# Attention's division by logarithm, exponential and a Newton step, and both residuals added on TensorE

**Profiler page.** One profiled execution on the slowest core, in us unless ns is written; L12 is line 12 of the kernel. 1 busy time (PEld: TensorE's weight loads), 2 busy tenths in 40 slices (PEclk: granted clock), 3 DMA queues, 4 the chain that ended last, 5 costly groups with the idle time before them and its releaser, 6 DMA issues. The chain is left out here.

```text
span 1618.7 us, 53235 instructions
## 1 busy us (share of the span) xinstructions
PE 1502.7 (93%) x20960; PEld 1325.7 (82%) x20960; DVE 1556.8 (96%) x5996; ACT 1088.4 (67%) x2964; POOL 417.2 (26%) x359
## 2 busy tenths in 40 slices
PE   2999999999999999999999999999999998989997
PEld 1788888988888888888788888788887887878887
DVE  5999999999999999999999999999999999999994
ACT  5567867766876678676758766686777755555641
POOL 3011223323222421243213324212422142211001
PEclk8999999999999999999999999999999999999999
DMA  5111101111101111011110111101111001111011
GB/s 182 28 28 28 28 4 27 29 28 28 28 2 28 28 35 28 2 35 28 34 28 4 33 28 34 28 5 32 28 34 34 22 15 34 34 35 34 12 29 37
DMA packets 26154, 48.51 MB, mean 30 GB/s; under 512 B 4528, under 2 KB 5680, under 8 KB 25776
## 3 DMA queue, kind: packets, MB, share of 16 engines
q1 hardware_dynamic: 25904, 45.11, 10.7%
HBM read 7.34 MB, written 4.19 MB: 7 GB/s over the span
## 5 line engine op out<-in xcount | busy, mean ns | idle before, releaser
L522 PE MATMUL acc<-upw,sg 128*128 128x128 f32 x4096 | 484.6, 277 | 0.0
L522 PEld LDWEIGHTS acc<-upw,sg 128*128 128x128 f32 x4096 | 470.0, 192 | 2.6
L604 ACT ACTIVATE sg<-stream 128x512 f32<-128x512 f32 x512 | 305.9, 598 | 171.5 <-PE stream L489 147.0
L487 PE MATMUL stream<-xs,down 128*128 128x128 f16 x2048 | 353.6, 220 | 36.7 <-ACT flipped L751 15.5
L488 PE MATMUL stream<-xs,down 128*128 128x128 f16 x2048 | 353.2, 220 | 0.0
L489 PE MATMUL stream<-xs,down 128*128 128x128 f16 x2048 | 353.1, 220 | 0.0
L1138 DVE TENSOR_TENSOR sg<-sg,gate 128x1024 f32<-128x1024 f32 x256 | 304.8, 1206 | 26.1 <-PE gate L511 26.1
L511 PEld LDWEIGHTS gate<-vbd,hot_b 128*128 128x128 f16 x8192 | 258.8, 99 | 63.0 <-DMA vbd<-vw 43.9
L511 PE MATMUL gate<-vbd,hot_b 128*128 128x64 f16 x8192 | 270.0, 194 | 37.0 <-DMA vbd<-vw 27.1
L1128 DVE TENSOR_TENSOR hot_b<-iota_b,b 128x4096 f16<-128x4096 f16 x128 | 301.2, 2373 | 0.0
L487 PEld LDWEIGHTS stream<-xs,down 128*128 128x128 f16 x2048 | 201.7, 98 | 56.8 <-ACT flipped L751 22.3
(11 more groups left out here) (141 smaller groups left out, 2626.6 us busy)
## 6 DMA issues: line engine op xcount, KB each, us to landing
vbd<-vw SPq DMA_DIRECT2D x128, 192.0 KB, 3.6
vbd<-vw SPq DMA_DIRECT2D x128, 64.0 KB, 2.0
out<-x_all SPq DMA_DIRECT2D x16, 256.0 KB, 2.1
x_all<-x SPq DMA_DIRECT2D x1, 3584.0 KB, 12.6
sg<-down_t SPq DMA_DIRECT2D x1, 1024.0 KB, 6.7
x_all<-x SPq DMA_DIRECT2D x1, 512.0 KB, 3.5
sg<-w_gu_t SPq DMA_DIRECT2D x1, 256.0 KB, 4.3
w_qkv<-w_qkv_t SPq DMA_DIRECT2D x1, 192.0 KB, 3.8
```

Of the source, the lines that this page charges most:

```text
L487: pe.matmul(o, down[:, 0, e], xs[:, odd, 0, tok], start=True, stop=False)
L522: pe.matmul(acc[:, t, :], sg[:, t % 2, a, :], upw[:, a, :], start=(a == 0), stop=False)
L604: act.activation(sg[:, t % 2, 4 * j:4 * j + 4, :].rearrange("p a t -> p (a t)"), bank(f"down {t}", m, j), ACT.Silu).then_inc(dn_out, 1)
```

**Timings so far.**

| what | value |
|---|---|
| median of three runs | 1621.17 us (1618.44 to 1621.31) |
| profiled execution, own time | 1620.48 us |
| profiled execution, span | 1618.7 us |
| TensorE matmul (PE) | 1502.7 us, 93% |
| TensorE weight load (PEld) | 1325.7 us, 82% |
| VectorE (DVE) | 1556.8 us, 96% |
| ScalarE (ACT) | 1088.4 us, 67% |
| GpSimd (POOL) | 417.2 us, 26% |

**Task.**

```python
def ffn(h):                                   # 4 heads, 8 of 2048 experts each
    scores, experts = two_stage_top_k(h)
    ew = silu(h . down[experts]) * softmax(scores)
    return silu(h @ w_gate.T) * (h @ w_up.T) @ w_down.T + sum(ew * up[experts])

def attn(x):
    q, k, v = split(rms_norm(x) @ w_qkv.T)
    q, k = rms_norm(q), rms_norm(k)
    w = exp(k)
    kv, w = cumsum(w * v, axis=1), cumsum(w, axis=1)
    y = sigmoid(q) * kv / (w + 1e-6)
    u, g = split(y @ w_swiglu.T)
    return x + (u * silu(g)) @ w_out.T

x = x + 0.5 * ffn(layernorm(x))
x = x + attn(layernorm(x))
x = x + 0.5 * ffn(layernorm(x))
```

**Change tried.** The divisor's reciprocal becomes exp(-ln(d)) on ScalarE with a Newton step: GpSimd multiplies divisor and numerator by the seed r, and VectorE forms (d r - 2)(-v r), v having been stored negated. The scales of q and k get the same treatment in place of a power on GpSimd. The residuals are summed in PSUM by a product with the unit matrix, and ScalarE copies the sum to `x_all`; the factor 0.5 goes into the weights once. Attention has six stages instead of five, in groups of four blocks over six slots. The two parts of `vw` are made by one instruction instead of two.

```diff
-            begin = m + m // 2 + 1
-            divide = begin + 5 if m % 2 and m < NB - 1 else begin + 4
-            mix_slots += [[begin, begin + 1, begin + 2, divide, divide + 1]]
+            begin = 6 * (m // 4) + m % 4 + 1
+            mix_slots += [[begin, begin + 1, begin + 2, begin + 4, begin + 5, begin + 6]]
...
             def mix_out(m):
                 pe.wait_ge(h_d, m + 1)
+                pe.wait_ge(xs_d, TPB * m + TPB)
...
-                    mm = pe.matmul(o[:, tok], s_gate[:, tok], w_o[:], start=True, stop=True)
+                    pe.matmul(o[:, tok], s_gate[:, tok], w_o[:], start=True, stop=False)
+                    mm = pe.matmul(o[:, tok], ident[:], x_all[:, m * TPB + t, :], start=False, stop=True)
...
             def experts_up(n, t, odd):
...
+                pe.matmul(acc[:, t, :], ident[:], x_all[:, order[n][1] * TPB + t, :], start=False, stop=False)
...
             def take_residual(n):
                 act.wait_ge(up_mm, 4 * n + 4)
-                act.wait_ge(xlo_d, min(n + 3, SLOTS))
-                act.activation(tail[:], flat(acc[:]), ACT.Copy, scale=0.5).then_inc(acc_out, 1)
+                act.copy(flat(x_all[:, rows_of(order[n][1]), :]), flat(acc[:])).then_inc(res_d, 1)
...
+            def take_mix(m):
+                act.wait_ge(o_mm, m + 1)
+                act.copy(flat(x_all[:, rows_of(m), :]), bank("o", m)).then_inc(mix_d, 1)
...
                     act.activation(wexp[:], wexp[:], ACT.Exp).then_inc(exp_d, 1)
                     for m in mixed(n, 1):
+                        scale_seeds(m)
+                    for m in mixed(n, 3):
+                        share_seeds(m)
+                    for m in mixed(n, 1):
+                        scale_seeds_out(m)
+                    for m in mixed(n, 3):
+                        share_seeds_out(m)
+                    for m in mixed(n, 1):
                         exponentials(m)
                     act.activation(table_one[:], ones[:, 0:1], ACT.Silu)
+                for m in mixed(n, 5):
+                    take_mix(m)
...
-                pool.tensor_tensor(rqk[:], msq[:], mhalf[:], ALU.pow).then_inc(rqk_d, 1)
+                pool.tensor_tensor(rqk[:], rqk_seed[:], half_msq[:], ALU.mult).then_inc(rqk_d, 1)
+                pool.wait_ge(rqk_d, 4 * m + 1)
+                pool.tensor_tensor(rqk[:], rqk[:], rqk_seed[:], ALU.mult).then_inc(rqk_d, 1)
+                pool.wait_ge(rqk_d, 4 * m + 2)
+                pool.tensor_tensor(rqk[:], c15[:], rqk[:], ALU.subtract).then_inc(rqk_d, 1)
+                pool.wait_ge(rqk_d, 4 * m + 3)
+                pool.tensor_tensor(rqk[:], rqk_seed[:], rqk[:], ALU.mult).then_inc(rqk_d, 1)
...
-            def residual(n):
-                pool.wait_ge(acc_out, n + 1)
-                xv = x_all[:, rows_of(order[n][1]), :]
-                pool.tensor_tensor(xv, xv, by_tile(tail[:]), ALU.add).then_inc(res_d, 1)
+            def refine(m):
+                buf = m % 4
+                pool.wait_ge(inv_d, 2 * m + 2)
+                pool.tensor_tensor(wkv[:, buf, 0], wkv[:, buf, 0], q_exp[:, buf], ALU.mult).then_inc(near_d, 1)
+                pool.wait_ge(share_d, 3 * m + 3)
+                pool.tensor_tensor(wkv[:, buf, 1], wkv[:, buf, 1], q_exp[:, buf], ALU.mult).then_inc(near_d, 1)
...
-                dve.reciprocal(share, share).then_inc(y_d, 1)
...
-                dve.tensor_tensor(share, share, wkv[:, m % 4, 1], ALU.mult).then_inc(y_d, 1)
+                dve.scalar_tensor_tensor(share, share, 2.0, wkv[:, m % 4, 1], ALU.subtract, ALU.mult).then_inc(y_d, 1)
...
-            def mix_residual(m):
-                dve.wait_ge(o_mm, m + 1)
-                dve.wait_ge(xs_d, TPB * m + TPB)
-                xv = x_all[:, rows_of(m), :]
-                dve.tensor_tensor(xv, xv, by_tile(bank("o", m)), ALU.add).then_inc(mix_d, 1)
```

More of the change, by code:

```diff
@@ L110, in emit @@
         w_t = sb("w_t", [P, TPB * GR])
-        w_2 = sb("w_2", [P, 2, TPB * GR, 2], F16)
+        w_2 = sb("w_2", [P, TPB * GR, 2, 2], F16)
         vw = sb("vw", [P, TPB, GR, 2, NA], F16)
@@ L126, in emit @@
         msq = sb("msq", [P, 2 * TPB])
+        half_msq = sb("half_msq", [P, 2 * TPB])
+        rqk_seed = sb("rqk_seed", [P, 2 * TPB])
+        c15 = sb("c15", [P, 2 * TPB])
         rqk = sb("rqk", [P, 2 * TPB])
@@ L178, in emit @@
         up_mm = sem("up_mm")
-        acc_out = sem("acc_out")
+        w_half = sem("w_half")
         res_d = sem("res_d")
@@ L202, in emit @@
         share_d = sem("share_d")
+        seed_d = sem("seed_d")
+        inv_d = sem("inv_d")
+        near_d = sem("near_d")
         y_d = sem("y_d")
@@ L278, in stream_uses @@
                 cur, nxt, second = n >= 0, 0 <= n + 1 < SLOTS, n + 2 < SLOTS
-                uses += [("yt", m, 0) for m in mixed(n, 4)]
+                uses += [("yt", m, 0) for m in mixed(n, 5)]
                 if nxt:
@@ L283, in stream_uses @@
                     uses += [("down 1", n, j) for j in range(4)]
-                uses += [(kind, m, 0) for m in mixed(n, 4) for kind in ("g", "u")]
+                uses += [(kind, m, 0) for m in mixed(n, 5) for kind in ("g", "u")]
                 if nxt:
@@ L292, in stream_uses @@
                     uses += [("turn", n + 2, 0)]
-                uses += [("o", m, 0) for m in mixed(n, 4)]
+                uses += [("o", m, 0) for m in mixed(n, 5)]
                 uses += [("off", seq, 0) for seq in totalled(n)]
@@ L328, in emit @@
         twice = [P, TPB * GR, 2]
-        N_IDENT = 4
-        N_CONST = 11
+        N_IDENT = 5
+        N_CONST = 12
         steps = (["pairs_a", "pairs_b"] + ["score"] * (TPB * H) + ["step_x", "shifted"] + ["pos"] * (TPB * H)
@@ L363, in emit @@
         picked = pair[:].rearrange("p m c -> p (m c)")[:, 0:2 * TPB * H * K].rearrange("p (s m k) -> p s m k", s=2, k=K)
-        tail = x_t
         bclamp = bits[:].rearrange("p r c -> p (r c)").bitcast(F32)
@@ L451, in turn_y @@
             def turn_y(m):
-                pe.wait_ge(y_d, 2 * m + 2)
+                pe.wait_ge(y_d, m + 1)
                 flip(empty("yt", m), wkv[:, m % 4, 0]).then_inc(yt_mm, 1)
@@ L517, in experts_up @@
                 if t == 0:
-                    wait(pe, acc_out, n)
+                    wait(pe, res_d, n)
                 tok = slice(t * P, (t + 1) * P)
@@ L529, in body @@
             def body(n, cur, nxt, second, odd):
-                for m in mixed(n, 4):
+                for m in mixed(n, 5):
                     turn_y(m)
@@ L570, in body @@
                     pe.wait_ge(w_late, 16 * 5)
+                    pe.wait_ge(w_half, 2)
                 if nxt:
@@ L621, in store_twice @@
                 act.wait_ge(tail_d, at(m, "w_t"))
-                act.copy(w_2[:, 0], w_t[:, :, None].broadcast_to(twice)).then_inc(twice_d, 1)
+                act.copy(w_2[:, :, 0], w_t[:, :, None].broadcast_to(twice)).then_inc(twice_d, 1)
                 act.wait_ge(tail_d, at(m, "b_t"))
@@ L628, in take_turned @@
                 act.copy(xs[:, odd, 0, :], bank("turn", m)).then_inc(xcp_d, 1)
-                wait(act, res_d, m - 2)
                 act.copy(x_t[:], bank("turn", m)).then_inc(xcp_d, 1)
@@ L701, in take_z @@
                 wait(act, qkv_mm, 3 * m)
-                wait(act, uv_mm, 2 * mixed_by(mix_slots[m][0], 4))
+                wait(act, uv_mm, 2 * mixed_by(mix_slots[m][0], 5))
                 act.copy(flipped[:], bank("zt", m)).then_inc(zt_out, 1)
@@ L709, in take_qkv @@
                 act.copy(flat(wkv[:, buf, 0]), bank("qkv", m, 0)).then_inc(qkv_out, 1)
-                wait(act, share_d, 3 * (m - 4) + 2)
+                wait(act, near_d, 2 * (m - 4) + 2)
                 act.wait_ge(qkv_mm, 3 * m + 2)
@@ L713, in take_qkv @@
                 act.wait_ge(qkv_mm, 3 * m + 3)
-                act.copy(flat(wkv[:, buf, 1]), bank("qkv", m, 2)).then_inc(qkv_out, 1)
+                act.activation(flat(wkv[:, buf, 1]), bank("qkv", m, 2), ACT.Copy, scale=-1.0).then_inc(qkv_out, 1)
             def mean_squares(m):
@@ L724, in mean_squares, with scale_seeds, scale_seeds_out, share_seeds @@
                 act.wait_ge(sq_d, 8 * m + 8)
-                wait(act, rqk_d, m)
                 act.activation(msq[:], ssq[:], ACT.Copy, scale=1.0 / P, bias=RMS_EPS).then_inc(ss_d, 1)
+                wait(act, rqk_d, 4 * m)
+                act.activation(half_msq[:], ssq[:], ACT.Copy, scale=0.5 / P, bias=0.5 * RMS_EPS).then_inc(ss_d, 1)
+            def scale_seeds(m):
+                act.wait_ge(ss_d, 2 * m + 1)
+                wait(act, rqk_d, 4 * m)
+                act.activation(rqk_seed[:], msq[:], ACT.Ln).then_inc(seed_d, 1)
+            def scale_seeds_out(m):
+                act.wait_ge(seed_d, 2 * m + 1)
+                act.activation(rqk_seed[:], rqk_seed[:], ACT.Exp, scale=-0.5).then_inc(seed_d, 1)
+            def share_seeds(m):
+                act.wait_ge(share_d, 3 * m + 2)
+                act.activation(flat(q_exp[:, m % 4]), flat(wkv[:, m % 4, 0]), ACT.Ln).then_inc(inv_d, 1)
```

(76 more changed lines are left out.)

**Forecast.** The prediction took TensorE to become the bound: 1621 us, less 27 (72 of old idle time minus 45 of added products), plus 50 of stalls, gives 1644, taken as 1640 us; range 1602 to 1680.

**Effect.** Slower: a run takes 6.9% more time than it did.

The changed kernel takes 1733.8 us in the median of four runs (1730.92 to 1734.25), against 1620.63 us for four runs of the kernel before: a ratio of 1.0694 (1.0679 to 1.0710), slower by 6.9%.

A forecast was written before the change was run, and what follows sets the result against it.

The forecast's parts named there:

- 40 to 80 us, of which I count 50 as TensorE stalls: ScalarE's exponential section ahead of its bank copies: additions in some 16 slots total 40 to 80 us, 50 stalling TensorE.
- 2.5 to 5 us: Time added per slot to ScalarE's exponential section by logarithm, exponential, small pairs, Newton wait, mixed-row copy and perhaps table loads.
- VectorE's relief: Reciprocal (53.5 us) and second residual (10.8 us) leave VectorE, 64 us plus a little from `vw`; it stands near 1490 us.
- TensorE would become the bound: Over the whole kernel, TensorE would stand near 1548 us against VectorE near 1490 and so set the pace.
- 45 us of added products: On TensorE, 192 fp32 products with the unit matrix for both residuals, 0.237 us each, add 45 us.
- The credit for TensorE's old waits: TensorE's 72 us idle in the steady stretch: if all vanished, the gain after 45 us of products would be 27 us.
- Perhaps one or two more table loads: In ScalarE's exponential section, perhaps one or two further loads of 1.28 us each, within the added 2.5 to 5 us.
- The new slot plan: Attention's new plan packs four attention slots in a row; mentioned without a size.

**Why the prediction was wrong.**

The forecast was slower, by 1.2%, 1640 us with a range up to 1680. The way was right and the size was not: the kernel takes 1733.8 us, 6.9% more than the 1620.6 before.

The main cause is ScalarE's longer section of exponentials, which stands in ScalarE's program order ahead of the copies that free the three PSUM banks through which TensorE's short-lived results go. With the logarithms alone undone, and what serves them (reciprocal back on VectorE, the power back on GpSimd, both residuals still on TensorE), the kernel took 1647.8 us: they own about 85 of the 113 us lost, although undoing them raises VectorE's busy time by 48.5 us.

TensorE's time shows where the 114 us of added span stand:

| term | forecast | measured |
|---|---|---|
| stops for ScalarE's copies out of the banks (23 us before, 108 after) | +50 | +85 |
| other waits of TensorE (93 us before, 54 after) | -72 | -38 |
| products with the unit matrix | +45 | +48 |
| lower clock | none | +19 |

Point by point:

- The step that failed is "40 to 80 us, of which I count 50 as TensorE stalls". The mechanism was right: ScalarE's section got longer and TensorE stopped behind it. The length of the section was near the upper end of the "2.5 to 5 us" that the forecast had added: 10.9 us from its first load to the first bank taken out, where it had been 6.6, or 6.0 with the logarithms undone. The discount was wrong, for in the slot that was read the added time passed to TensorE in full: it stood 6.7 us, where 1.8 us remained with the logarithms undone, 4.9 us on both engines. Over the run its stops for these copies rose by 85 us instead of 50.
- The forecast put nothing down for the clock that a stop costs. After that stop of 6.7 us TensorE worked at half clock for 5.7 us more, and its first product took 0.61 us, where it took 0.38 before the stop and 0.39 after the stop of 1.8 us. Without the products with the unit matrix the changed kernel's TensorE was busy 1521.5 us for the work that took 1502.7 before, 19 us more; against the kernel with the logarithms undone, which has the same products, the changed one was busy 27 us more (1569.8 and 1542.8). The mean clock fell from 0.989 to 0.959.
- VectorE's relief was right: the forecast had it near 1490 us, it measured 1498.3. It bought nothing, since VectorE now waits 110 us, where it waited 2.8, for scores that ScalarE copies late.
- That TensorE would become the bound, with 45 us of added products counting in full, was wrong. The products are there, 48 us of busy time, but leaving them out of the changed kernel gained only 17.5 us, and about 8 us with the logarithms undone as well. Without them 28 of the 48 us came back as idle time of TensorE.
- The credit for TensorE's old waits, all 72 us in the steady stretch, was an upper bound that the forecast took as it stood; over the whole run these waits fell by 38 us.
- "Perhaps one or two more table loads" was two in every slot that took logarithms, 50 in all. With a single table for both functions, loaded by hand, and nothing else changed, the kernel took 1685.2 us: the loads alone cost 47 of the 85 us. What the logarithms, exponentials and Newton steps cost apart from each other was not measured. In the changed kernel's trace a logarithm and the exponential behind it take a load each: 16 and 16 at the scales of q and k, 9 and 9 at the divisor. The Trainium skill ("ScalarE: Activation LUTs", section "Table sets: the hidden batching unit") says that a logarithm followed by an exponential needs one load, as one set has both. The trace of the changed kernel does not agree. With the shared table placed by hand, the trace agrees: one load serves the whole section.
- The new slot plan was named but given no term. With reciprocal, powers and residuals all as before and only the plan and its small companions kept, the kernel took 1637.3 us, 1.0% more than before: 16 us.

The place of ScalarE's copy of the mixed rows (attention's output with its residual), which also stands behind this section, is not the cause. With that residual back on VectorE the kernel gained 6 us only, and the stops moved to the next banks that ScalarE takes out: the waits for those grew from 22 to 78 us. Whether the logarithms would cost less behind all these copies was not tried.

The parts that were measured by undoing them do not add exactly: 85 us of logarithms, 8 of products and 16 of plan make 109 of 113, and each was measured with the others in a given state. What within the 16 us is the plan and what its companions (the merged `vw`, the halved weights, the order of GpSimd's work) was not tried.

**What to carry to other kernels.**

Before moving work to an engine with a lower busy share, look at where in its program order the work will stand: ScalarE was 67% busy, and 4.9 us more in one section ahead of the PSUM drains (10.9 instead of 6.0) made four of every six slots 4 to 8 us longer. Count the table loads in the trace, not from the functions: two functions that one table could hold took two loads of 1.28 us each time. And price a TensorE stop with the clock that may follow it: here each stop of 6.7 us that was read cost clock, and of those of 2 to 3 us some did and some did not.

**What the runs showed of the hardware.**

The granted clock fell to half, 1.2 GHz, during a stop of TensorE of 6.7 us and returned to full 5.7 us after it had work again: 0.60 and 0.55 on average in the stretch with the stop and in the next, 1.00 on either side. The Trainium skill ("TensorE: Matmul & The Clock Gate", Part 1) gives the same two levels, half rate for an idle engine and full rate for a busy one, and the rows of this stop agree. After another stop of 6.7 us in the same kernel, the one that ended at 516 us, full clock was back after 2.9 us.

Shorter stops went either way. In the kernel with the logarithms undone the products ran at full speed after a stop of 1.8 us, and the clock was 0.63 in the 4.6 us after one of 2.1 us. Two stops of 3.0 us in that kernel were followed by a clock of 1.00 and of 0.66. So the length of a stop alone did not tell here whether the clock fell.

A table load took 1283 ns in each group of loads, and the activation that needed it began 0.01 or 0.02 us after its end. Of the 64 us of loads that were removed, 47 came back in the time of the kernel.
